# One fp32 product instead of three bf16 products for the one-hot gate matrices of a retrieval FFN, with the diagonal blocks filled by ScalarE

## The chip, the cores and the metric

The kernel runs on the 8 cores of one Trainium2 chip. Every core runs the same program on its own 512 tokens; the cores exchange nothing. The metric is device time in microseconds of the slowest core. Engines are named as in the profile: PE (TensorE, with PEld for its weight loads), DVE (VectorE), ACT (ScalarE), POOL (GpSimd) and SP (the queue that issues most DMAs).

## The reference, cut to what matters

A layer norm, a product-key FFN, an attention-like branch and the FFN again. The change touches the FFN alone, which runs twice (stages s = 0 and 1).

```
q = (x @ Wq).reshape(b, t, H, 2, DK)                     # H = 4 heads, 128 keys a side
s1, i1 = top_k(sim1, 8);  s2, i2 = top_k(sim2, 8)
final_scores, pk_idx = top_k(s1[..., :, None] + s2[..., None, :], 8)
final_indices = (i1 * 128 + i2) at pk_idx                # 32 experts of 4096 a token
hidden = silu(einsum('btd,bthkd->bthk', x, e_down[final_indices]))
hidden = hidden * relu(final_scores)
out = einsum('bthk,bthkd->btd', hidden, e_up[final_indices])
x = x + 0.5 * out
```

## The kernel before

**Dense form.** A core holds 4 tiles of 128 tokens. Tile 0 gathers its experts' rows by index (`gather`, `project`, `add`). Tiles 1 to 3 run dense: PE multiplies them with all 4096 experts, 128 experts an item, 32 items `down(s, i)` (12 matmuls of 384 columns) and then 32 items `up(s, u, d)`. Between the two, `hid` is multiplied by a gate matrix that holds, for each token and expert, the score of that expert or zero.

**The gate matrix.** For one token it is a product of two one-hot matrices over its 32 picks: `hot2` (32 picks by 128 second indices) and `hot1` (32 picks by 32 first indices, with the score in place of the one). Four tokens lie on the 128 partitions at once, 32 picks each; so `hot1` is laid out with four diagonal blocks (`q` = 0 to 3), and one product of 128x128 by 128x128 gives the gates of four tokens. A batch is 8 such products, 32 tokens; there are 4 batches a tile, 12 a stage, 24 in all. A bf16 one-hot is exact but a score is not, so the score is split into three bf16 parts, and each product is three bf16 matmuls (L1042 to L1045) that accumulate in PSUM: 24 matmuls a batch.

**Who makes what.** DVE's `merge` finds the picks of a tile in steps; steps 10 to 14 split the score into three bf16 parts. `one_hots` then makes, for each batch, `eq` (L799), `hot2` (L803), the product `s1` of `eq` with the three parts (L807), and copies `s1` into the four diagonal blocks of `hot1` (L813, four copies); merge steps of a later tile are put between these instructions, by the counts in `SHARES`. PE's `gates(s, t, b)` waits for `hot_done`. ACT's `gates_copy` (L539) copies the columns of later items out of PSUM into `hid`, and DVE's `gates_mult` (L866) multiplies those of earlier items in place.

**What sets the order.** Every engine's queue is written out by hand and runs in order. `GATES_AT` = 8, 9, 11, 13, 15, 16, 18, 20, 22, 23, 25, 27 is the item ahead of which PE runs each batch: mostly two items lie between batches, but only one between batches 0 and 1, 4 and 5, 8 and 9. ACT's loop over the items does, for item i: `gates_copy` if a batch is due, `silu(s, i)` (which waits for PE's item i, and for `tmp` slots for POOL's gate multiplications L449), then `weights_high` of item i+6 (L511, which waits for the DMA of the raw weights). `down(s, i)` needs the silu of item i-4 and the split weights of item i. POOL takes the low part of the weights (L391) and multiplies gates (L449).

Of the kernel before, what the change touches and what calls it, by code (L numbers as in the profile page):

```python
# [8 lines left out]
BF16 = mybir.dt.bfloat16  # L9
# [6 lines left out]
P = 128  # L16
# [21 lines left out]
GI = 4  # L38
GH = GB // GI
# [47 lines left out]
def build_program():  # L87
# [20 lines left out]
    with ExitStack() as ctx:  # L108
# [14 lines left out]
        hot1 = sb("hot1", [P, 2, QT, GH, 3, STEPS, GI], BF16)  # L123
        hot2 = sb("hot2", [P, 2, GH, P, GI], BF16)
        eq = sb("eq", [P, STEPS, GB], BF16)
        s1 = sb("s1", [P, 3, STEPS, GB], BF16)
        pick = sb("pick", [P, ND, 5, NG], BF16)
# [21 lines left out]

        lay_t = s64[:, 0:2, :, :].rearrange("p h a b -> p (h a b)")[:, 0:3 * NG].rearrange("p (a g) -> p a g", a=3)  # L150
        rest = s64[:, 2, :, :].rearrange("p a b -> p (a b)").rearrange("p (a g) -> p a g", a=2)
        part = sb("part", [P, 2, NG], BF16)
        stat = sb("stat", [P, NT, 12])
        iota1 = sb("iota1", [P, STEPS, GB], BF16)
        iota2 = sb("iota2", [P, P, GI], BF16)
# [56 lines left out]
        s1_done = sem("s1_done")  # L212
        hot_done = sem("hot_done")
# [35 lines left out]
        SHARES = [[7, 6, 6, 6], [4, 4, 4, 3], [0] * NB]  # L249
        NORM = 3  # L250
        MERGE = 15
        MERGE0 = 10

        MERGES = [(1, MERGE), (0, MERGE0), (2, MERGE), (3, MERGE)]
# [116 lines left out]
        def _(pool):  # L371
# [30 lines left out]
            def gather(s, k):  # L402
# [8 lines left out]
                pool.wait_ge(merge_c, merged(s, 0, MERGE0))  # L411
# [55 lines left out]
            pool.iota(iota1[:], pattern=[[1, STEPS], [0, GB]], base=0, channel_multiplier=0,  # L467
                      allow_small_or_imprecise_dtypes=True).then_inc(const_c, 1)
            pool.iota(iota2[:], pattern=[[1, P], [0, GI]], base=0, channel_multiplier=0,
# [31 lines left out]
        def _(act):  # L501
# [149 lines left out]
        def _(dve):  # L651
# [64 lines left out]
            def merge(s, t, k):  # L716
# [48 lines left out]
                elif k == 9:  # L765

                    dve.transpose(lay_t.rearrange("p a b -> p (a b)"), lay[:].rearrange("p a b -> p (a b)")).then_inc(merge_c, 1)
                elif k == 10:

                    dve.tensor_copy(part[:, 0, :], lay_t[:, 2, :])  # L770
                    dve.tensor_copy(pick[:, t - 1, 0:2, :], lay_t[:, 0:2, :]).then_inc(merge_c, 1)
                elif k == 11:
                    dve.tensor_tensor(rest[:, 0, :], lay_t[:, 2, :], part[:, 0, :], ALU.subtract)
                    dve.tensor_copy(pick[:, t - 1, 2, :], part[:, 0, :]).then_inc(merge_c, 1)
                elif k == 12:
                    dve.tensor_copy(part[:, 1, :], rest[:, 0, :]).then_inc(merge_c, 1)
                elif k == 13:
                    dve.tensor_tensor(rest[:, 1, :], rest[:, 0, :], part[:, 1, :], ALU.subtract)
                    dve.tensor_copy(pick[:, t - 1, 3, :], part[:, 1, :]).then_inc(merge_c, 1)
                elif k == 14:  # L780
                    dve.tensor_copy(pick[:, t - 1, 4, :], rest[:, 1, :]).then_inc(merge_c, 1)

            def one_hots(s, d, b):
# [19 lines left out]
                dve.tensor_tensor(hot2[:, n % 2, :, :, :], iota2[:].unsqueeze(1).to_broadcast([P, GH, P, GI]),  # L803
                                  picks[:, 1, :].rearrange("p (h g) -> p h g", g=GI).unsqueeze(2).to_broadcast([P, GH, P, GI]), ALU.is_equal)
                merge_next()
                dve.wait_ge(eq_done, n + 1)
                dve.tensor_tensor(s1[:], eq[:].unsqueeze(1).to_broadcast([P, 3, STEPS, GB]),  # L807
                                  picks[:, 2:5, :].unsqueeze(2).to_broadcast([P, 3, STEPS, GB]), ALU.mult).then_inc(s1_done, 1)
                merge_next()
                dve.wait_ge(s1_done, n + 1)  # L810
                for q in range(QT):
                    part_rows = slice(NG * q, NG * q + NG)
                    ins = dve.tensor_copy(hot1[part_rows, n % 2, q, :, :, :, :].rearrange("p h k i g -> p (k i) h g"),  # L813
                                          s1[part_rows, :, :, :].rearrange("p k i (h g) -> p (k i) h g", g=GI))
                    if q + 1 < QT:
                        merge_next()
                ins.then_inc(hot_done, 1)
# [403 lines left out]
```

## Time and profile before

| what | value |
|---|---|
| median of 3 runs | 461.38 us (459.7 to 463.39) |
| profiled execution, its own time | 461.52 us |
| its span on the slowest core (core 3) | 460.0 us |
| spans of the 8 cores | 449.1 to 460.0 us |
| busy in that span | PE 411.3, PEld 367.1, DVE 388.7, ACT 190.8, POOL 249.2 us |

The profile is of one execution. The span is that of the slowest core; 1.5 us of the time lie around it. The time of a stage is read from the first and the last matmul of that stage; a mean over the whole span mixes stages with different limits.

### The profile page before, as it was taken

How to read it: one execution, taken by the hardware profiler on the slowest of the kernel's cores; microseconds unless marked ns; L12 is line 12 of the kernel's file. 1: busy time of each engine (PE TensorE's matmuls, PEld its weight loads, DVE VectorE, ACT ScalarE, POOL GpSimd, SP SyncE). 2: the span in 40 equal slices, each digit the busy share in tenths (PEclk: the TensorE clock that was granted, in tenths of full speed). 3: DMA queues.
4: the chain of work that ended last, by engine and by line, in shares of the span. 5: the costliest groups of instructions: out<-in, count | busy, mean ns of one | idle time of the engine just before them, and what ended most of it. 6: DMA issues, size and time to landing. Idle time of an engine off the chain costs nothing.

```text
span 460.0 us, 8934 instructions; the slowest of 8 cores (449.1 to 460.0 us)
## 1 busy us (share of the span) xinstructions
PE 411.3 (89%) x2365; PEld 367.1 (80%) x2365; DVE 388.7 (85%) x984; ACT 190.8 (41%) x477; POOL 249.2 (54%) x244
## 2 busy tenths in 40 slices
PE   5798858959989979899879889899999997998887
PEld 5798748959989957677657889899999995777665
DVE  2689999997776989999976689988757699999995
ACT  2233313423332555556632314334333454556661
POOL 3957996492574569889631100103305064889872
PEclk9798958999998999999999999899999999899999
DMA  7308543573434424556660123723544333343542
GB/s 198 115 1 223 180 149 102 147 213 127 143 106 145 145 75 141 158 168 166 173 218 12 51 90 122 247 76 118 189 143 134 127 113 110 105 130 113 190 142 91
DMA packets 30066, 62.04 MB, mean 135 GB/s; under 512 B 9846, under 2 KB 10486, under 8 KB 30016
## 3 DMA queue, kind: packets, MB, share of 16 engines
q1 hardware_dynamic: 20512, 54.05, 37.2%
q0 software_dynamic: 9504, 7.41, 6.4%
q8 instruction: 20, 0.33, 0.3%
q14 instruction: 30, 0.25, 0.2%
HBM read 79.21 MB, written 9.44 MB: 193 GB/s over the span
## 4 chain that ended last, share of the span: by engine, by line
PE 43%; DVE 27%; issue 15%; DMA 9%; POOL 3%; ACT 2%; DVEq 0%; SPq 0%; ACTq 0%; POOLq 0%
PE B L996 23%; PE O L1044 12%; DMA rows<-experts,idx 6%; DVE w L874 5%; PE O L996 4%; DVE B L844 4%; DVE rows L828 2%; DVE i L697 2%; POOL hs L398 2%; DMA hid<-query_weights 2%; DVE v L688 1%; DVE hot L813 1%; DVE pos L732 1%; DMA raw<-weights 1%; DVE s L744 1%
## 5 line engine op out<-in xcount | busy, mean ns | idle before, releaser
L996 PE MATMUL O<-w,hs 128*128 128x512 f32 x576 | 139.3, 398 | 14.0 <-POOL hs L398 7.1
L996 PE MATMUL B<-xT,w 128*128 128x384 f32 x768 | 146.4, 348 | 0.0
L996 PEld LDWEIGHTS O<-w,hs 128*128 128x128 f32 x576 | 107.0, 190 | 45.1 <-issue 23.5
L996 PEld LDWEIGHTS B<-xT,w 128*128 128x128 f32 x768 | 139.3, 197 | 0.0
L412 POOL DMA_INDIRECT rows<-experts,idx x64 | 78.7, 1230 | 60.6 <-DVE s L724 38.6
L511 ACT CAST w<-raw 128x512 fp32r<-128x512 f32 x128 | 78.6, 619 | 21.0 <-DMA raw<-weights 19.5
L1044 PE MATMUL O<-hot 128*128 128x128 bf16 x576 | 72.1, 297 | 16.7 <-DVE hot L813 16.7
L1044 PEld LDWEIGHTS O<-hot 128*128 128x128 bf16 x576 | 64.4, 118 | 22.0 <-issue 21.1
L391 POOL TENSOR_TENSOR w<-raw,w 128x512 fp32r<-128x512 f32 x36 | 47.4, 1323 | 56.8 <-ACT w L511 56.4
L398 POOL TENSOR_TENSOR hs<-hid,hs 128x384 fp32r<-128x384 f32 x56 | 59.8, 1071 | 13.7 <-ACT hs L577 12.5
L874 DVE TENSOR_TENSOR w<-raw,w 128x512 fp32r<-128x512 f32 x60 | 62.0, 1033 | 2.1 <-ACT w L511 2.1
L813 DVE COPY hot<-s 32x768 bf16<-32x768 bf16 x96 | 43.8, 456 | 2.4
L449 POOL TENSOR_TENSOR hid<-hid,tmp 128x128 f32<-128x128 f32 (+1 forms) x28 | 20.8, 761 | 41.9 <-ACT hid L539 36.5
L556 ACT ACTIVATE tmp<-B 128x384 f32<-128x384 f32 (+2 forms) x46 | 18.1, 394 | 59.5 <-PE B L996 54.2
L545 ACT ACTIVATE hval<-hval 128x1 f32<-128x1 f32 x66 | 13.5, 205 | 55.4 <-DVE rows L828 55.4
L844 DVE SCALAR_TENSOR_TENSOR B<-rows,hval,B 128x512 f32<-128x512 f32 x48 | 35.7, 744 | 0.0
L866 DVE TENSOR_TENSOR hid<-hid,O 128x288 f32<-128x288 f32 (+2 forms) x24 | 16.5, 687 | 22.2 <-ACT hid L539 12.2
L828 DVE SCALAR_TENSOR_TENSOR rows<-rows,B 128x512 f32<-128x512 f32 x50 | 33.8, 676 | 1.1 <-DMA rows<-experts,idx 1.1
L539 ACT COPY hid<-O 128x736 f32<-128x736 f32 (+2 forms) x24 | 14.1, 588 | 49.5 <-PE O L1044 49.5
L996 PE MATMUL B<-xT,wq 128*128 128x256 f32 x192 | 26.9, 303 | 6.3 <-DVE xT L672 6.3
L577 ACT CAST hs<-hid 128x384 fp32r<-128x384 f32 x64 | 32.0, 504 | 0.1
L996 PEld LDWEIGHTS B<-xT,wq 128*128 128x128 f32 x192 | 26.0, 211 | 7.4 <-issue 7.4
(107 smaller groups left out, 420.5 us busy)
## 6 DMA issues: line engine op xcount, KB each, us to landing
raw<-weights SPq DMA_DIRECT2D x64, 512.0 KB, 3.9
lows<-w SPq DMA_DIRECT2D x16, 512.0 KB, 5.0
w<-lows SPq DMA_DIRECT2D x16, 512.0 KB, 4.9
xres<-x SPq DMA_DIRECT2D x4, 256.0 KB, 6.0
hid<-query_weights SPq DMA_DIRECT2D x2, 512.0 KB, 7.7
rows<-last_expert POOLq DMA_DIRECT2D x2, 512.0 KB, 4.1
rows<-experts,idx POOLq DMA_INDIRECT x64, 4.1
y<-xres SPq DMA_DIRECT2D x4, 256.0 KB, 2.0
```

What stands on the lines that cost most here:

```text
L391: pool.tensor_tensor(slot[:, L, :], raw[:, n // 2 % NR, n % 2, :], slot[:, H, :].bitcast(F32), ALU.subtract).then_inc(split_pool, 1)
L398: pool.tensor_tensor(slot[:, L, :], hid[:, u, :], slot[:, H, :].bitcast(F32), ALU.subtract).then_inc(hid_low_pool, 1)
L412: pool.indirect_dma_start(slot, None, experts_d, bass.IndirectOffsetOnAxis(ap=idx[:, k - 1:k], axis=0), bounds_check=last_expert, oob_is_e ...
L449: pool.tensor_tensor(cols, cols, tmp[:, i % NTMP, 0:a * P], ALU.mult).then_inc(gate_pool, 1)
L511: act.copy(w[:, n % NW, H, :], raw[:, p % NR, n % 2, :]).then_inc(w_high, 1)
L577: act.copy(hs[:, u % NH, H, :], hid[:, u, :]).then_inc(hid_high, 1)
L813: ins = dve.tensor_copy(hot1[part_rows, n % 2, q, :, :, :, :].rearrange("p h k i g -> p (k i) h g"), s1[part_rows, :, :, :].rearrange("p k ...
L828: dve.scalar_tensor_tensor(out=down_row, in0=down_row, scalar=1.0, in1=xs_row, op0=ALU.mult, op1=ALU.mult, accum_out=hval[:, 0, k:k + 1]). ...
L844: dve.scalar_tensor_tensor(out=sum_out, in0=up_row, scalar=hval[:, 2, k:k + 1], in1=sum_in, op0=ALU.mult, op1=ALU.add).then_inc(added, 1)
L874: dve.tensor_tensor(slot[:, L, :], raw[:, n // 2 % NR, n % 2, :], slot[:, H, :].bitcast(F32), ALU.subtract).then_inc(split_dve, 1)
L996: ins = pe.matmul(out, lhs(a), rhs(b), start=first and k == 0, stop=last and k == 2)
L1044: ins = pe.matmul(out[:, g, :], hot2[:, n % 2, g // GI, :, g % GI], hot1[:, n % 2, :, g // GI, k, :, g % GI], start=k == 0, stop=k == 2)
```

## The change

One-hot tiles, picks and scores become fp32, and the score is no longer split: merge has 10 steps instead of 15 and its transpose writes `pick` directly. `gates` does one fp32 matmul in place of three bf16 ones. DVE makes `eq`, the gated one-hot `gated1` (one multiplication for all four blocks) and `hot2`; the four copies into the diagonal blocks move to ACT, in the new `place_values`, and `SHARES` is adapted to the fewer merge steps. The one-hot tiles' constants on POOL get smaller (`iota1`, `iota2`, and the memset of `hot1`: 2048 fp32 in place of 6144 bf16).

```diff
-        hot1 = sb("hot1", [P, 2, QT, GH, 3, STEPS, GI], BF16)
-        hot2 = sb("hot2", [P, 2, GH, P, GI], BF16)
-        eq = sb("eq", [P, STEPS, GB], BF16)
-        s1 = sb("s1", [P, 3, STEPS, GB], BF16)
-        pick = sb("pick", [P, ND, 5, NG], BF16)
+        hot1 = sb("hot1", [P, 2, QT, GB, STEPS])
+        hot2 = sb("hot2", [P, 2, GB, P])
+        eq = sb("eq", [P, GB, STEPS])
+        gated1 = sb("gated1", [P, 2, GB, STEPS])
+        pick = sb("pick", [P, ND, 3, NG])
...
-        SHARES = [[7, 6, 6, 6], [4, 4, 4, 3], [0] * NB]
+        SHARES = [[5, 5, 5, 5], [3, 3, 2, 2], [0] * NB]
-        MERGE = 15
-        MERGE0 = 10
-        MERGES = [(1, MERGE), (0, MERGE0), (2, MERGE), (3, MERGE)]
+        MERGE = 10
+        MERGES = [(1, MERGE), (0, MERGE), (2, MERGE), (3, MERGE)]
...
+            def place_values(s, m):
+                n = s * BATCHES + m
+                act.wait_ge(value_done, n + 1)
+                if n >= 2:
+                    act.wait_ge(g_mm, n - 1)
+                for q in range(QT):
+                    rows_of = slice(NG * q, NG * q + NG)
+                    ins = act.copy(hot1[rows_of, n % 2, q, :, :], gated1[rows_of, n % 2, :, :])
+                ins.then_inc(placed, 1)
...
                         gates_copy(s, t, b)
+                        if t * NB + b + 1 < BATCHES:
+                            place_values(s, t * NB + b + 1)
                     silu(s, i)
                     weights_high(s * ITEMS + i + NW)
+                    if i + 1 == GATES_AT[0]:
+                        place_values(s, 0)
...
-                dve.tensor_tensor(eq[:], iota1[:], picks[:, 0, :].unsqueeze(1).to_broadcast([P, STEPS, GB]), ALU.is_equal).then_inc(eq_done, 1)
+                if n:
+                    dve.wait_ge(value_done, n)
+                dve.tensor_tensor(eq[:], iota1[:].unsqueeze(1).to_broadcast([P, GB, STEPS]),
+                                  picks[:, 0, :].unsqueeze(2).to_broadcast([P, GB, STEPS]), ALU.is_equal).then_inc(eq_done, 1)
+                merge_next()
+                dve.wait_ge(eq_done, n + 1)
+                if n >= 2:
+                    dve.wait_ge(placed, n - 1)
+                dve.tensor_tensor(gated1[:, n % 2, :, :], eq[:], picks[:, 2, :].unsqueeze(2).to_broadcast([P, GB, STEPS]),
+                                  ALU.mult).then_inc(value_done, 1)
                 merge_next()
                 if n >= 2:
                     dve.wait_ge(g_mm, n - 1)
...
+                dve.tensor_tensor(hot2[:, n % 2, :, :], iota2[:].unsqueeze(1).to_broadcast([P, GB, P]),
+                                  picks[:, 1, :].unsqueeze(2).to_broadcast([P, GB, P]), ALU.is_equal).then_inc(hot2_done, 1)
+                while following:
+                    merge_next()
...
-                pe.wait_ge(hot_done, n + 1)
+                pe.wait_ge(hot2_done, n + 1)
+                pe.wait_ge(placed, n + 1)
...
-                    for k in range(3):
-                        ins = pe.matmul(out[:, g, :], hot2[:, n % 2, g // GI, :, g % GI], hot1[:, n % 2, :, g // GI, k, :, g % GI],
-                                        start=k == 0, stop=k == 2)
+                    ins = pe.matmul(out[:, g, :], hot2[:, n % 2, g, :], hot1[:, n % 2, :, g, :], start=True, stop=True)
```

ACT's queue at the end of item 7 and the first batch of a stage, before (L558 is a silu, L511 the high part of weights, L539 `gates_copy`):

```order
L558 ACTIVATE hid<-B 128x384
L511 CAST w<-raw 128x512
L539 COPY hid<-O 128x23x4x8
L558 ACTIVATE hid<-B 128x384
L511 CAST w<-raw 128x512
```

And the same place after; L563 is the silu, L505 the weights, L533 `gates_copy`, L543 `place_values`:

```order
L563 ACTIVATE hid<-B 128x384
L505 CAST w<-raw 128x512
L543 COPY hot<-gated 32x256 x4
L533 COPY hid<-O 128x23x4x8
L543 COPY hot<-gated 32x256 x4
L563 ACTIVATE hid<-B 128x384
L505 CAST w<-raw 128x512
```

The copies of batch 0 stand behind the silu of item 7 and the weights behind that; the copies of batch n+1 stand right behind `gates_copy` of batch n and ahead of the next silu.

DVE's queue at batch 5 of a stage before, with the merge steps of tile 3 in between (L739, L744, L747, L760 to L762 are merge; L866 is `gates_mult` of batch 4):

```order
L799 TENSOR_TENSOR eq<-iota,pick 128x256
L739 TENSOR_TENSOR s<-j,iota 128x512
L803 TENSOR_TENSOR hot<-iota,pick 128x1024
L744 TENSOR_TENSOR s<-s,i 128x256 x2
L807 TENSOR_TENSOR s<-eq,pick 128x768
L747 TENSOR_REDUCE i<-s 128x64
L813 COPY hot<-s 32x96x2x4
L760 TENSOR_SCALAR clamp<-i 128x32
L761 TENSOR_SCALAR lay<-i 128x32
L762 TENSOR_SCALAR lay<-f 128x32
L813 COPY hot<-s 32x96x2x4 x3
L866 TENSOR_TENSOR hid<-hid,O 128x16x4x8
```

And after (L796 `eq`, L802 `gated1`, L807 `hot2`; L745 to L753 are merge; L858 is `gates_mult`):

```order
L796 TENSOR_TENSOR eq<-iota,pick 128x256
L745 TENSOR_SCALAR j<-pos 128x32
L746 TENSOR_SCALAR j<-pos 128x32
L802 TENSOR_TENSOR gated<-eq,pick 128x256
L748 TENSOR_TENSOR s<-j,iota 128x512
L807 TENSOR_TENSOR hot<-iota,pick 128x1024
L753 TENSOR_TENSOR s<-s,i 128x256 x2
L858 TENSOR_TENSOR hid<-hid,O 128x16x4x8
```

Three instructions make a batch's tiles where seven did, and `hot2` comes last of them; the three merge instructions L760 to L762 come a batch later.

## Rows read from the trace of the kernel before

**Rows 1.** The page, its part 1: busy us (share of the span) xinstructions.

```profile
PE 411.3 (89%) x2365; PEld 367.1 (80%) x2365; DVE 388.7 (85%) x984; ACT 190.8 (41%) x477; POOL 249.2 (54%) x244
```

**Rows 2.** Timeline of PE, stage 1 down: start, us, instruction, [idle before <-releaser].

```profile
275.37 16.81 PE L996 MATMUL B<-xT,w 128*128 128x384 f32 x96
293.94 2.99 PE L1044 MATMUL O<-hot 128*128 128x128 bf16 x24 [1.76 <-DVE hot L813]
...
300.28 3.01 PE L1044 MATMUL O<-hot 128*128 128x128 bf16 x24
303.03 4.45 PE L996 MATMUL B<-xT,w 128*128 128x384 f32 x24
307.32 3.01 PE L1044 MATMUL O<-hot 128*128 128x128 bf16 x24
...
366.44 3.00 PE L1044 MATMUL O<-hot 128*128 128x128 bf16 x24
```

**Rows 3.** Timeline of PE, stage 0 down.

```profile
62.90 2.98 PE L1044 MATMUL O<-hot 128*128 128x128 bf16 x24 [7.48 <-DVE hot L813]
...
92.17 3.00 PE L1044 MATMUL O<-hot 128*128 128x128 bf16 x24
...
101.94 2.99 PE L1044 MATMUL O<-hot 128*128 128x128 bf16 x24 [4.65 <-DVE hot L813]
...
136.59 2.99 PE L1044 MATMUL O<-hot 128*128 128x128 bf16 x24 [1.17 <-DVE hot L813]
139.34 5.99 PE L996 MATMUL B<-xT,w 128*128 128x384 f32 x24
145.16 3.01 PE L1044 MATMUL O<-hot 128*128 128x128 bf16 x24
```

**Rows 4.** Timeline of PE: 4 fp32 products (L1117); 16 at the start (L1131).

```profile
243.45 1.16 PE L1117 MATMUL B<-hid 128*128 128x128 f32 x8
244.44 0.60 PE L1100 MATMUL B<-ident,hid 128*128 128x128 f32 x4
...
2.85 5.43 PE L1131 MATMUL O<-ident 128*128 128x128 f32 x32 [2.85 <-POOL ident L376]
```

**Rows 5.** Timeline of DVE, stage 1: pick and batch 0, batch 2, an fp32 addition.

```profile
285.55 0.26 DVE L767 STREAM_TRANSPOSE s<-lay 128x96 f32<-128x96 f32 x1
...
287.63 0.29 DVE L799 TENSOR_TENSOR eq<-iota,pick 128x256 bf16<-128x256 bf16 x1
...
301.94 0.68 DVE L803 TENSOR_TENSOR hot<-iota,pick 128x1024 bf16<-128x1024 bf16 x1
302.54 0.68 DVE L739 TENSOR_TENSOR s<-j,iota 128x512 bf16<-128x512 uint32 x1
303.14 0.55 DVE L807 TENSOR_TENSOR s<-eq,pick 128x768 bf16<-128x768 bf16 x1
...
311.87 0.42 DVE L724 TENSOR_TENSOR s<-v 128x256 f32<-128x256 f32 x1
```

**Rows 6.** Tile `hot`, the copies L813: duration ns min/median/max, first and last start.

```profile
L813 DVE COPY hot<-s x96: 329/352/2127, 56.8 to 365.2; 32x768 bf16<-32x768 bf16 x96
```

**Rows 7.** Timeline of ACT, stage 1.

```profile
292.66 0.61 ACT L511 CAST w<-raw 128x512 fp32r<-128x512 f32 x1
...
303.37 0.77 ACT L539 COPY hid<-O 128x736 f32<-128x736 f32 x1 [1.84 <-PE O L1044]
...
305.67 0.38 ACT L558 ACTIVATE hid<-B 128x256 f32<-128x256 f32 x1
305.93 0.62 ACT L511 CAST w<-raw 128x512 fp32r<-128x512 f32 x1
```

**Rows 8.** Timeline of ACT, stage 0: ahead of batch 0 and of batch 4's copy.

```profile
59.86 0.61 ACT L511 CAST w<-raw 128x512 fp32r<-128x512 f32 x1
...
94.19 0.28 ACT L556 ACTIVATE tmp<-B 128x128 f32<-128x128 f32 x1 [2.78 <-POOL hid L449]
...
95.26 0.59 ACT L539 COPY hid<-O 128x512 f32<-128x512 f32 x1
```

More of the change, by code:

```diff
@@ L37 @@
 GB = 8
-GI = 4
-GH = GB // GI
 NB = NG // GB
@@ L148, in build_program @@
         lay = sb("lay", [P, 3, HK])
-        lay_t = s64[:, 0:2, :, :].rearrange("p h a b -> p (h a b)")[:, 0:3 * NG].rearrange("p (a g) -> p a g", a=3)
-        rest = s64[:, 2, :, :].rearrange("p a b -> p (a b)").rearrange("p (a g) -> p a g", a=2)
-        part = sb("part", [P, 2, NG], BF16)
         stat = sb("stat", [P, NT, 12])
-        iota1 = sb("iota1", [P, STEPS, GB], BF16)
-        iota2 = sb("iota2", [P, P, GI], BF16)
+        iota1 = sb("iota1", [P, STEPS])
+        iota2 = sb("iota2", [P, P])
         iota8 = sb("iota8", [P, TOP], BF16)
@@ L211, in build_program @@
         eq_done = sem("eq_done")
-        s1_done = sem("s1_done")
-        hot_done = sem("hot_done")
+        value_done = sem("value_done")
+        hot2_done = sem("hot2_done")
+        placed = sem("placed")
         g_mm = sem("g_mm")
@@ L410, in gather @@
                     return
-                pool.wait_ge(merge_c, merged(s, 0, MERGE0))
+                pool.wait_ge(merge_c, merged(s, 0, MERGE))
                 pool.indirect_dma_start(slot, None, experts_d, bass.IndirectOffsetOnAxis(ap=idx[:, k - 1:k], axis=0),
@@ L466, in _ @@
             query_weights_low(2)
-            pool.iota(iota1[:], pattern=[[1, STEPS], [0, GB]], base=0, channel_multiplier=0,
+            pool.iota(iota1[:], pattern=[[1, STEPS]], base=0, channel_multiplier=0,
                       allow_small_or_imprecise_dtypes=True).then_inc(const_c, 1)
-            pool.iota(iota2[:], pattern=[[1, P], [0, GI]], base=0, channel_multiplier=0,
+            pool.iota(iota2[:], pattern=[[1, P]], base=0, channel_multiplier=0,
                       allow_small_or_imprecise_dtypes=True).then_inc(const_c, 1)
@@ L545, in pick_hidden @@
                 act.activation(hval[:, 1, k:k + 1], hval[:, 0, k:k + 1], ACT.Silu).then_inc(pick_silu, 1)
-                act.wait_ge(merge_c, merged(s, 0, MERGE0))
+                act.wait_ge(merge_c, merged(s, 0, MERGE))
                 act.wait_ge(pick_silu, n + 1)
@@ L765, in merge @@
                 elif k == 9:
[L767 to L781, printed above, removed]
+                    dve.transpose(pick[:, t - 1, :, :].rearrange("p a b -> p (a b)"), lay[:].rearrange("p a b -> p (a b)")).then_inc(merge_c, 1)
             def one_hots(s, d, b):
@@ L802, in one_hots @@
                     dve.wait_ge(g_mm, n - 1)
[L803 to L817, printed above, removed]
-                merge_next()
+                dve.tensor_tensor(hot2[:, n % 2, :, :], iota2[:].unsqueeze(1).to_broadcast([P, GB, P]),
+                                  picks[:, 1, :].unsqueeze(2).to_broadcast([P, GB, P]), ALU.is_equal).then_inc(hot2_done, 1)
+                while following:
+                    merge_next()
             def project(s, k):
```

## The prediction

> **What bounds the kernel now.** The page comes first: PE is the busiest engine and DVE close behind it [rows 1], but a mean over the span does not say which of them ends last where the change lies, so I read the timeline of PE in the two down phases, where all 24 batches of gates run. In stage 1 [rows 2] only batch 0 waits (1.76 us, for DVE's last copy into `hot1`); from there PE goes from item to batch to item without an idle entry, and from the start of the first batch to that of the last it takes 366.44 - 293.94 = 72.50 us. There PE is the bound, and a batch costs it 303.03 - 300.28 = 2.75 us, 0.115 us for each of 24 matmuls; two items and the hand-over then take 4.29 us until 307.32. In stage 0 [rows 3] the same 12 batches and 19 items take 145.16 - 62.90 = 82.26 us, 9.76 us more: there PE waits for DVE again and again (4.65 us ahead of batch 5, 1.17 us ahead of batch 10), and an item pair behind such a wait is stretched (5.99 us at 139.34 against 4.45 us in stage 1). So the change has two things to win: PE time in every batch, and DVE's lateness in stage 0. The up phases (the rest of each stage) hold no gates and are left as they are.
>
> **PE: 24 batches.** Each batch loses 24 bf16 matmuls and gets 8 fp32 matmuls of the same 128x128 by 128x128 shape. The trace has this operation: `branch_diagonal` multiplies fp32 tiles of just this shape, 4 products in 244.44 - 243.45 = 0.99 us from start to start, each written as two records [rows 4], so 0.2475 us a product and 1.98 us a batch. The nearest row on the other side is the warm-up, 16 products in 5.43 us, 0.34 us each and 2.71 us a batch, which is almost the bf16 price; it is the first work of an engine that stood idle. I take 1.98 us, since the gates run inside a stream of matmuls like `branch_diagonal`, and keep 2.71 us for the range. That gives 0.77 us a batch, 18.5 us for 24 if all of it is on the path; in stage 1 it is (nothing else makes PE wait there), 12 x 0.77 = 9.2 us.
>
> The rule that speaks against this is in the Trainium skill, "FP8 and Floating Point Precision", section "TensorE Precision Notes": a true fp32 product takes four passes through the array, where the three bf16 parts take one each. The trace shows two records and 0.2475 us a product, less than three bf16 matmuls at 0.115 us, so by the trace the passes are not the price; at that price a pass the rule would give 477 us, the slower rival below.
>
> **ACT: the four copies.** No row shows an fp32 copy of 32 partitions by 256 elements within SBUF. Below it stands the silu of 256 elements out of PSUM, 305.93 - 305.67 = 0.26 us from start to start; above it the 512-element cast within SBUF, 0.61 us with nothing overlapped [rows 7]. So four take 1.04 to 2.44 us; I take 1.3 us, nearer the first, since ACT's instructions overlap in these rows. ACT is 41% busy [rows 1] and has the room, but its queue is in order, so the place matters. For batch 0 the copies stand behind the silu of item 7 and the weights of item 13. In stage 1 that cast ends at 292.66 + 0.61 = 293.27 us [rows 7]; with 1.3 us of copies and 0.1 us to hand over PE starts at 294.7 instead of 293.94: **0.7 us lost**. The five merge steps less that DVE does ahead of L799 (287.63 us [rows 5]) are worth nothing there, because ACT is now late. In stage 0 the cast of item 13 ends at 59.86 + 0.61 = 60.47 us [rows 8]; so PE starts at 61.9 instead of 62.90: **1.0 us won**, however early DVE is.
>
> For the other batches, `place_values` of batch n+1 follows `gates_copy` of batch n, which costs at most 0.77 us [rows 7]. Copy and placing then take about 0.7 + 1.3 + 0.1 = 2.1 us behind the end of batch n. PE has two items in between (4.2 us) 16 times out of 22, and one (2.1 us, from 16.81 us for 8 items [rows 2]) ahead of batches 1, 5 and 9. So the placing is hidden by the items, at the three close pairs of each stage just so; without that cover it would cost 1.3 us a batch. What is queued behind a waiting placement are the next silu and the next weight cast; PE needs that silu three items later and that weight six items later, so 1.3 us of delay reach nobody. In stage 0 ACT itself is sometimes late behind POOL: the silu ahead of batch 4's copy waited for POOL's gate multiplication, and that copy started at 95.26 us [rows 8], only 0.1 us after batch 4 itself was over (92.17 + 3.00 us [rows 3]). With PE's batch 0.77 us shorter, this chain no longer hides: about 0.9 us of PE wait ahead of batch 5, and some 0.4 us ahead of batch 9 by the same pattern.
>
> **DVE: seven instructions become three, five merge steps fall away.** fp32 prices: 256 elements 0.42 us, 512 elements 0.68 us [rows 5]; by that slope 1024 elements take 1.2 us. So a batch needs 0.42 + 0.42 + 1.2 = 2.04 us where it needed 0.29 + 0.68 + 0.55 + 4 x 0.352 = 2.93 us by the undisturbed rows [rows 5, 6]. `hot2` alone gets dearer, 0.68 to 1.2 us, but the four copies go. In stage 0 single copies took up to 2.1 us against a median of 0.35 us [rows 6], while POOL worked; the new instructions, with two SBUF inputs, may be hit as well, so I count on no more than that the removed work took its own delays with it. In stage 1 all this is worth nothing, as DVE is not the bound there. In stage 0, ahead of batch 5, the tiles of six batches cost DVE 6 x 0.9 = 5.3 us less, and the five merge steps of tile 2 another 1.8 us (from the transposition's end at 285.81 to L799 at 287.63 in stage 1 [rows 5]); against that stand the 4.65 us of waiting and PE's coming 1.0 + 5 x 0.77 = 4.9 us earlier. That leaves 2.4 us, of which the delays of the removed copies take most: I keep 1 us. Of the 9.76 us by which stage 0 is worse than stage 1, I leave 3.5 us: 1.3 us for ACT behind POOL (above), 1 us for DVE at batch 5, 1.2 us of slower matmuls behind such a wait. Bounds: 0 (nothing left) and 9.76 us (all comes back).
>
> **POOL and the queues.** The smaller memset and iotas come ahead of the first weights, which wait for ACT anyway. No DMA moves in the program. The weights arrive fast enough: 8 items without gates ran at 2.1 us each in stage 1 [rows 2], so a pair of items needs 4.2 us of supply where the new batch period is 6.3 us. The extra wait in PE's queue (two semaphores for one) costs nothing to speak of, 24 times.
>
> **The sum.** Against the profiled execution's 461.5 us (0.1 us from the median):
> - stage 0, first batch: -1.0 us;
> - stage 0, first to last batch: 72.5 - 11 x 0.77 + 3.5 = 67.5 us instead of 82.26, -14.8 us; the last batch itself -0.8 us;
> - stage 1, first batch +0.7 us; 12 batches -9.2 us.
>
> Together -25.1 us: **436 us**. With the bounds of stage 0's rest it is 433 to 443 us.
>
> **The rivals.**
> - *Stage 0 keeps its waits.* DVE's fp32 instructions are held up while POOL works just as the copies were, or ACT behind POOL takes DVE's place, and the 9.76 us stay. Only PE's share is won: 436.4 + 6.3 = 443 us. For it: copies of up to 2.1 us [rows 6] and the wait for POOL [rows 8]; against it: less DVE work.
> - *ACT's copies become the bound.* If a copy takes 0.61 us, the hand-over is 3.2 us and PE waits 1.1 us at the 6 close pairs, each wait followed by an item pair slowed by 1.5 us as at 139.34 [rows 3], and 1.1 us more at both first batches: 6 x 2.6 + 2.2 = 18 us, 454 us.
> - *fp32 at the warm-up's price.* 2.71 us a batch: PE wins 0.04 us a batch, stage 0's 6.3 us remain: about 454 us.
> - *Slower: fp32 in four passes, each at the price of a bf16 matmul.* 8 x 4 x 0.115 = 3.68 us a batch, +0.93 us, 24 times +22 us, less the 6.3 us of stage 0 and 0.3 us at the first batches: 477 us. It decides from 0.345 us a product on; `branch_diagonal` at 0.2475 us speaks against it, the warm-up at 0.34 us is not far below.
> - *Nothing arrives.* The down phases shorten, but the up phases, where PE waits for DVE and the gathers, lose as much: 461 us. Nothing in these rows links the two, as the gathers are issued by item.
>
> **How the numbers follow.** A run of this kernel tells a change of about 1% (4.6 us) from none. Chances: the forecast with its bounds short of the first rival (429 to 441 us) 0.69; stage 0 keeps its waits 0.14; ACT's copies 0.06; warm-up price 0.04; nothing arrives 0.04; slower 0.03. Faster by over 1%: 0.69 + 0.14 + 0.06 + 0.04 = 0.93; same 0.04; slower 0.03. The range reaches from 429 us to 447 us. The lower end is stage 0's rest gone (433 us), the copies at their lower bound at the two first batches (0.5 us), and no slowed items behind these (1.4 us each: 72.50 us in stage 1 against 11 x 7.04 - 3 x 2.1 = 71.1 us). The upper end lies past the first rival.
>
> **What would show it.** `gates` as 16 records a batch, 2.0 us from its start to the next item's; stage 1 from first to last batch in about 64.0 us without idle entries; in stage 0 about 67.5 us; PE's first batch released by ACT's copies, near 61.9 us in stage 0, and 0.7 us later than before in stage 1; ACT's copies 1.3 us for four; `hot2` near 1.2 us on DVE. I am wrong if the fp32 product takes over 0.3 us in the stream, if ACT's copies release PE in most batches, or if stage 0 stays 10 us longer than stage 1.

## The result and the profile after

The changed kernel takes 446.99 us (median of 4 runs, 446.15 to 448.88) against 460.54 us for the kernel before beside it (4 runs, 459.45 to 463.39): ratio 0.9701, 95% interval 0.9653 to 0.9749, so 3% faster. That is 13.5 us where the forecast had 25, and the time lies 0.01 us inside the upper end of its range. The profiled execution took 448.88 us, with a span of 447.3 us on core 2, its slowest. In the experiments some executions had cores at a lower granted clock for a stretch, which widens the ranges given: without them e1 took 449.87 and 453.0 us, e4 438.0 us and e8 429.98 and 432.52 us. The stage times below are means over the eight cores of each profiled execution, of e4 over cores 2 to 5.

The page's part 1, the answer to [rows 1]: PE lost 22 us of work and DVE 33, and ACT got 38.

```profile
PE 389.0 (87%) x2173; PEld 345.1 (77%) x2173; DVE 355.3 (79%) x840; ACT 228.4 (51%) x573; POOL 245.7 (55%) x244
```

The timeline of PE in stage 1 (start, us, instruction, idle before and its releaser), the answer to [rows 2]; the second fence is core 0 of the same execution, where the steady rows follow each other.

```profile
270.26 16.81 PE L988 MATMUL B<-xT,w 128*128 128x384 f32 x96
289.96 3.61 PE L1036 MATMUL O<-hot 128*128 128x128 f32 x16 [2.88 <-ACT hot L543]
...
296.35 2.02 PE L1036 MATMUL O<-hot 128*128 128x128 f32 x16 [0.66 <-ACT hot L543]
...
353.78 2.02 PE L1036 MATMUL O<-hot 128*128 128x128 f32 x16 [0.60 <-DVE hid L858]
```

```profile
283.04 3.00 PE L1036 MATMUL O<-hot 128*128 128x128 f32 x16 [2.88 <-ACT hot L543]
285.70 3.06 PE L988 MATMUL B<-xT,w 128*128 128x384 f32 x12
...
300.81 1.95 PE L1036 MATMUL O<-hot 128*128 128x128 f32 x16
302.51 4.41 PE L988 MATMUL B<-xT,w 128*128 128x384 f32 x24
306.75 1.95 PE L1036 MATMUL O<-hot 128*128 128x128 f32 x16
```

A batch in the stream takes 302.51 - 300.81 = 1.70 us, 0.2125 us a product, 1.05 us less than before. But there are idle entries now where [rows 2] had none behind batch 0, and the first batch and the item behind it are slow (3.00 and 3.06 us, against 1.95 and 2.33 us). The granted clock over these two and the next batch is 0.81, and 1.00 in the steady stretch (windows of core 0; the number behind POOL's is the clock):

```profile
283.00:292.00 9.00, 8.88 (x52) 8.62 (x53) 2.48 (x9) 4.55 (x9) 1.06 (x1) 0.81 0.33 120
300.81:306.75 5.94, 5.94 (x41) 5.94 (x41) 4.96 (x17) 4.52 (x11) 2.83 (x5) 1.00 0.53 178
```

PE in stage 0, the answer to [rows 3]: ACT's copies stand where DVE's stood, and late in the stage a wait for DVE's gate multiplication.

```profile
63.03 3.75 PE L1036 MATMUL O<-hot 128*128 128x128 f32 x16 [10.23 <-ACT hot L543]
...
95.71 3.58 PE L1036 MATMUL O<-hot 128*128 128x128 f32 x16 [2.29 <-ACT hot L543]
...
120.75 2.02 PE L1036 MATMUL O<-hot 128*128 128x128 f32 x16 [1.50 <-ACT hot L543]
...
135.92 3.22 PE L1036 MATMUL O<-hot 128*128 128x128 f32 x16 [2.10 <-DVE hid L858]
```

ACT in stage 0 (the answer to [rows 7, 8]). The copies of batch 0 stand behind a cast that waits for its DMA; later ones wait for DVE's product `gated1`, and a silu waits for POOL, as before. Four copies take 1.64 us and do not overlap.

```profile
59.73 0.62 ACT L505 CAST w<-raw 128x512 fp32r<-128x512 f32 x1 [4.30 <-DMA raw<-weights]
...
61.15 1.64 ACT L543 COPY hot<-gated 32x256 f32<-32x256 f32 x4
...
87.34 1.65 ACT L543 COPY hot<-gated 32x256 f32<-32x256 f32 x4 [2.03 <-DVE gated L802]
...
92.40 0.28 ACT L561 ACTIVATE tmp<-B 128x128 f32<-128x128 f32 x1 [2.19 <-POOL hid L443]
```

Both engines' rows around the product of batch 2 (one timeline of all engines). The product takes 0.41 us elsewhere; here POOL's remainder lies inside it, and 1.79 is 0.41 and POOL's 1.28 us, and 0.1:

```profile
70.74 0.43 DVE L796 TENSOR_TENSOR eq<-iota,pick 128x256 f32<-128x256 f32 x1
...
71.43 1.79 DVE L802 TENSOR_TENSOR gated<-eq,pick 128x256 f32<-128x256 f32 x1
71.65 1.28 POOL L385 TENSOR_TENSOR w<-raw,w 128x512 fp32r<-128x512 f32 x1
```

The engines from the first to the last batch, stage 0 and stage 1 (windows: stretch, us, then busy us of PE, PEld, DVE, ACT and POOL, clock, DMA share, GB/s). The same 97 instructions cost DVE 54.0 us beside 49.1 us of POOL, and 39.7 us beside 15.8 us:

```profile
63.03:135.92 72.89, 64.95 (x404) 62.96 (x405) 54.04 (x97) 43.19 (x108) 49.12 (x55) 0.94 0.53 162
289.96:353.78 63.82, 61.98 (x405) 60.64 (x405) 39.70 (x97) 43.30 (x108) 15.77 (x19) 0.97 0.46 151
```

The stages of all kernels that ran, in us (means over the cores). "First" is from the first down item to the first batch, "batches" from the first batch's start to the last's, the time is the median.

| kernel | stage 0: first | batches | stage 1: first | batches | time |
|---|---|---|---|---|---|
| before | 25.84 | 80.35 | 18.56 | 72.23 | 460.54 |
| after | 26.05 | 72.74 | 19.70 | 63.45 | 446.99 |
| e1 copies on DVE | 20.18 | 88.46 | 16.65 | 62.76 | 455.23 |
| e2 one copy | 24.87 | 68.83 | 18.46 | 59.26 | 434.13 |
| e3 POOL light | 22.28 | 63.76 | 19.70 | 63.22 | 432.11 |
| e4 copies of batch 0 early | 20.47 | 74.88 | 16.65 | 62.02 | 442.65 |
| e5 gates first on POOL | 25.97 | 70.86 | 19.70 | 63.33 | 443.45 |
| e6 values a batch ahead | 25.36 | 69.44 | 19.94 | 62.45 | 441.31 |
| e7 remainders on DVE | 26.33 | 70.38 | 19.70 | 63.42 | 444.43 |
| e8 copies a batch ahead | 20.27 | 72.36 | 16.67 | 59.17 | 433.64 |
| e9 e8 and e5 | 20.40 | 71.26 | 16.65 | 59.17 | 434.07 |
| e10 before, POOL light | 20.35 | 72.38 | 18.56 | 72.25 | 446.65 |
| e11 e8, POOL light | 18.29 | 60.24 | 16.65 | 59.17 | 418.04 |
| e12 e8 and e7 | 20.58 | 70.31 | 16.65 | 59.17 | 431.73 |

So stage 0 still takes 72.74 - 63.45 = 9.3 us more than stage 1 from first to last batch (before: 80.35 - 72.23 = 8.1 us); the forecast left 3.5 us. Theory 1 was that the new hop over ACT makes it; theory 2, its rival, that POOL's work does, whatever engine copies.

### The profile page after: what moved, and what is told of

The parts are those of the page before. It is cut to its first block, busy times and chain, and to the rows that moved or that the text cites. A ratio compares the mean times of both kernels' runs of the same rounds, so it can differ in the third digit from the quotient of the medians.

```text
span 447.3 us, 8563 instructions; the slowest of 8 cores (437.5 to 447.3 us)
## 1 busy us (share of the span) xinstructions
PE 389.0 (87%) x2173; PEld 345.1 (77%) x2173; DVE 355.3 (79%) x840; ACT 228.4 (51%) x573; POOL 245.7 (55%) x244
## 4 chain that ended last, share of the span: by engine, by line
PE 39%; DVE 17%; issue 15%; DMA 12%; ACT 8%; POOL 7%; DVEq 0%; ACTq 0%; SPq 0%; POOLq 0%
PE B L988 22%; PE O L1036 8%; DMA rows<-experts,idx 6%; PE O L988 5%; DMA raw<-weights 4%; DVE w L866 4%; DVE rows L820 3%; DVE B L836 3%; ACT w L505 3%; POOL hs L392 3%; ACT hot L543 3%; DMA hid<-query_weights 2%; POOL w L385 2%; DVE gated L802 1%; PE O L1100 1%
## 5 line engine op out<-in xcount | busy, mean ns | idle before, releaser
L988 PEld LDWEIGHTS O<-w,hs 128*128 128x128 f32 x576 | 105.6, 188 | 48.6 <-issue 27.4
L988 PE MATMUL B<-xT,w 128*128 128x384 f32 x768 | 141.2, 340 | 0.0
L988 PEld LDWEIGHTS B<-xT,w 128*128 128x128 f32 x768 | 133.9, 190 | 0.1
L505 ACT CAST w<-raw 128x512 fp32r<-128x512 f32 x128 | 78.3, 616 | 26.2 <-DMA raw<-weights 17.9
L385 POOL TENSOR_TENSOR w<-raw,w 128x512 fp32r<-128x512 f32 x36 | 49.2, 1378 | 49.8 <-ACT w L505 49.4
L1036 PE MATMUL O<-hot 128*128 128x128 f32 x384 | 53.8, 300 | 22.9 <-ACT hot L543 19.1
L1036 PEld LDWEIGHTS O<-hot 128*128 128x128 f32 x384 | 51.0, 212 | 26.8 <-issue 26.8
L866 DVE TENSOR_TENSOR w<-raw,w 128x512 fp32r<-128x512 f32 x60 | 60.6, 1011 | 2.5 <-ACT w L505 2.5
L543 ACT COPY hot<-gated 32x256 f32<-32x256 f32 x96 | 38.7, 403 | 17.1 <-DVE gated L802 16.2
L858 DVE TENSOR_TENSOR hid<-hid,O 128x288 f32<-128x288 f32 (+2 forms) x24 | 16.3, 680 | 36.9 <-ACT hid L563 29.1
L807 DVE TENSOR_TENSOR hot<-iota,pick 128x1024 f32<-128x1024 f32 x24 | 31.1, 1295 | 0.0
L836 DVE SCALAR_TENSOR_TENSOR acc<-rows,hval,acc 128x512 f32<-128x512 f32 x14 | 21.2, 1511 | 12.4 <-ACT hval L553 12.4
```

Of the source, the lines that this page charges most:

```text
L385: pool.tensor_tensor(slot[:, L, :], raw[:, n // 2 % NR, n % 2, :], slot[:, H, :].bitcast(F32), ALU.subtract).then_inc(split_pool, 1)
L505: act.copy(w[:, n % NW, H, :], raw[:, p % NR, n % 2, :]).then_inc(w_high, 1)
L543: ins = act.copy(hot1[rows_of, n % 2, q, :, :], gated1[rows_of, n % 2, :, :])
L807: dve.tensor_tensor(hot2[:, n % 2, :, :], iota2[:].unsqueeze(1).to_broadcast([P, GB, P]), picks[:, 1, :].unsqueeze(2).to_broadcast([P, GB, ...
L836: dve.scalar_tensor_tensor(out=sum_out, in0=up_row, scalar=hval[:, 2, k:k + 1], in1=sum_in, op0=ALU.mult, op1=ALU.add).then_inc(added, 1)
L866: dve.tensor_tensor(slot[:, L, :], raw[:, n // 2 % NR, n % 2, :], slot[:, H, :].bitcast(F32), ALU.subtract).then_inc(split_dve, 1)
```

## The experiments

**e1: the copies back on DVE.** In place of `place_values`, behind `hot2` in `one_hots`:

```diff
+                merge_next()
+                dve.wait_ge(value_done, n + 1)
+                for q in range(QT):
+                    rows_of = slice(NG * q, NG * q + NG)
+                    ins = dve.tensor_copy(hot1[rows_of, n % 2, q, :, :], gated1[rows_of, n % 2, :, :])
+                ins.then_inc(placed, 1)
```

> The change with one part undone: VectorE makes the four copies into the diagonal blocks (behind hot2 and one merge step), ScalarE makes none; the fp32 products stay. Theory 1 (the hop over ScalarE): the batches of stage 0 wait because a batch's copies stand in ScalarE's ordered queue, behind VectorE's product and ahead of the silus and of hval. Then, first to last batch, stage 0 falls from 72.7 us (mean of the cores) below 70 us, no batch waits for ScalarE's copies, both first batches start earlier (stage 1: 19.7 us after the first down item becomes 17 to 17.5 us; stage 0: some 6 us earlier, as the copies no longer stand behind a weight cast that waits for its DMA), and the time is 434 to 440 us. Theory 2 (POOL): the waits come from VectorE's instructions, stretched while POOL works, and from ScalarE's silus waiting for POOL's gate; the hop is harmless. Then VectorE has more to do (2.04 us and four copies of at least 0.25 us a batch), stage 0 takes 74 to 78 us from first to last batch, and what the first batches win is about lost: 444 to 450 us. Stage 1 from first to last batch stays at 63 to 64 us under both.

Measured: 455.23 us (449.87 to 464.76), and stage 0 takes 88.46 us, beyond what either theory had. The first batches start as early as expected or earlier (16.65 us in stage 1). Without the hop stage 0 is 15.7 us longer; that speaks against theory 1 but does not exclude it, since DVE also got more work. The copies of `hot` by line and shape in stage 0 (62 to 135 us) and stage 1 (285 to 345 us), busy us and mean ns:

```profile
L809 DVE COPY hot<-gated 32x256 f32<-32x256 f32 x36 | 20.8, 578 | 0.4
...
L809 DVE COPY hot<-gated 32x256 f32<-32x256 f32 x40 | 13.1, 327 | 0.4
```

The same copy costs 0.33 us in stage 1 and 0.58 us beside POOL, with a longest of 3.76 us. On ACT it took 0.398 to 0.408 us wherever it ran. So what the change did right in stage 0 was to move these copies off DVE.

**e2: one copy of four on ACT.**

```diff
-                for q in range(QT):
+                for q in range(1):
```

> The change with one of the four copies per batch on ScalarE; the other three diagonal blocks are not filled, so the gates of three in four tokens are left out. This takes 1.23 us of the 1.64 us out of the hop and leaves its place in the queue and its wait for VectorE. Theory 1: the copies are in series with VectorE's product and the silus, stage 0 falls from 72.7 us by 0.5 to 1 us for each of the eight batches that wait, to 66 to 69 us, both first batches start 1.2 us earlier: 438 to 442 us. Theory 2: only the first batches gain, 444 to 445 us.

Measured: 434.13 us (432.48 to 445.08), ratio 0.9376 (0.9265 to 0.9488), less than either theory had. Stage 0 takes 68.8 us, as theory 1 expected; so ACT's 1.23 us do count there, 3.9 us in all. Neither theory expected that stage 1 falls too, from 63.45 to 59.26 us. Its batches were not bound by PE alone, and the hop costs 4.2 us there. As both stages gain alike, the excess of stage 0 stays at 68.83 - 59.26 = 9.6 us: the length of the hop is not its cause.

**e3: POOL's remainders made for 8 columns.**

```diff
+                cols = slice(0, 8) if NW <= n < STEPS else slice(0, 512)
-                pool.tensor_tensor(slot[:, L, :], raw[:, n // 2 % NR, n % 2, :], slot[:, H, :].bitcast(F32),
+                pool.tensor_tensor(slot[:, L, cols], raw[:, n // 2 % NR, n % 2, cols], slot[:, H, cols].bitcast(F32),
```

> The change with POOL's remainders of the weights of items 6 to 31 of stage 0 (1.38 us each) made for 8 of 512 columns, so that the other columns keep an older remainder. POOL is then nearly idle beside the batches of stage 0. Theory 2: stage 0 falls from 72.7 us to 64 to 66 us from first to last batch, as stage 1, 439 to 441 us in all. Theory 1: VectorE's stretched instructions and ScalarE's waits for POOL shorten, but the waits for VectorE's product ahead of the copies stay: 69 to 72 us, 443 to 446 us.

Measured: 432.11 us, ratio 0.9348 (0.9268 to 0.9427), less than either theory had; the first batch of stage 0 also comes 3.8 us earlier. Stage 0 takes 63.76 us and is as short as stage 1 (63.22 us): theory 2. Two groups of DVE by line (after above, e3 below; both 62 to 135 us), and in the last line the window of e3 from its first to its last batch:

```profile
L802 DVE TENSOR_TENSOR gated<-eq,pick 128x256 f32<-128x256 f32 x10 | 8.4, 838 | 0.7 <-DVE eq L796 0.7
...
L858 DVE TENSOR_TENSOR hid<-hid,O 128x512 f32<-128x512 f32 x4 | 2.7, 680 | 2.1 <-ACT hid L533 1.3 <-ACT hid L563 0.8
```

```profile
L803 DVE TENSOR_TENSOR gated<-eq,pick 128x256 f32<-128x256 f32 x10 | 4.2, 421 | 0.8 <-DVE eq L797 0.7
...
L859 DVE TENSOR_TENSOR hid<-hid,O 128x512 f32<-128x512 f32 x4 | 2.7, 686 | 9.3 <-ACT hid L534 5.4 <-ACT hid L564 3.9
...
60.60:124.50 63.90, 61.91 (x404) 60.51 (x404) 37.90 (x97) 43.32 (x108) 24.26 (x50) 0.97 0.60 181
```

DVE's product falls from 838 to 421 ns, its 97 instructions from 54.0 to 37.9 us. The gate multiplication, which reads one operand from PSUM (`O`), takes the same with and without POOL (680 and 686 ns). The rows of after show it at one place: the gate multiplication runs through beside a remainder, and `eq`, with its inputs in SBUF, takes 1.14 us beside the same remainder, where its mean in e3 is 418 ns.

```profile
96.21 0.69 DVE L858 TENSOR_TENSOR hid<-hid,O 128x512 f32<-128x512 f32 x1 [0.76 <-ACT hid L563]
96.38 1.28 POOL L385 TENSOR_TENSOR w<-raw,w 128x512 fp32r<-128x512 f32 x1
96.81 1.14 DVE L796 TENSOR_TENSOR eq<-iota,pick 128x256 f32<-128x256 f32 x1
```

So what stretches is work with its inputs in SBUF, where it meets a remainder. It goes the other way too: `hot2` took its usual 1.22 us at 114.48, and the remainder that started inside it, at 114.85, took 1.98 us where 1.28 is usual. In the mean `hot2` hardly changes, 1235 ns in after and 1211 ns in e3.

The Trainium skill says of this, in "SBUF — State Buffer", section "Terms", that VectorE and GpSimd share a pair of SBUF ports, which one of them holds for a whole instruction while the other stands still. The trace agrees in the sum: 1.79 us for a 0.41 us product around a 1.28 us remainder. Which of the two held the ports first it does not show, as the product's row starts 0.22 us ahead of the remainder's.

**e4: the copies of batch 0 two items earlier.**

```diff
-                    if i + 1 == GATES_AT[0]:
+                    if i + 1 == GATES_AT[0] - 2:
                         place_values(s, 0)
```

> The change with ScalarE's copies of batch 0 two items earlier in its queue in each stage (behind item 5 and the cast for item 11). In stage 1 VectorE's tile hot2 is ready at 283.7 us and PE has its 8 items until 287.1 us, so batch 0 starts 17.0 us after the first down item instead of 19.7: 2.7 us won. In stage 0 the copies no longer stand behind two casts that wait for the DMA of the weights; batch 0 starts near 56.8 us instead of 63.0. Theory 1: all later work moves with it, so that first to last batch stays at 72 to 73.5 us, and the time is 438 to 440 us. Rival: the weights' DMAs or POOL set the pace of stage 0, the later batches start no earlier, first to last batch grows to 76 to 79 us, and only stage 1's 2.7 us are left: 444 us.

Measured: 442.65 us (438.0 to 443.81), ratio 0.9527 (0.939 to 0.9663). Stage 1 starts its batches 3.0 us earlier and, without the pause ahead of them, takes another 1.4 us less. In stage 0 the first batch comes 5.6 us earlier, but the batches then take 74.9 us (73.4 to 76.7) against after's 72.7: of 5.6 us, about 3.4 stay. That lies between theory 1's 72 to 73.5 us and the rival's 76 to 79 us, and 438.0 us is theory 1's time; this run does not decide between them.

**e5 to e7: three ways in which POOL's work could cost it, one at a time.** e5 swaps two calls on POOL:

```diff
+                    gates_of(s, i)
                     if i + NW not in DVE_ITEMS and (s == 0 or i + NW >= STEPS):
                         weights_low(s * ITEMS + i + NW)
-                    gates_of(s, i)
```

> The change with two calls swapped on POOL in the down phases: the gate multiplications of an item come ahead of the remainder of the weights, which waits for ScalarE's cast. This tells two ways apart in which POOL's remainders can cost stage 0 its 9 us. Theory 2b: ScalarE's silus wait for a gate multiplication that stands behind a remainder (2.19 us at 92.40 and 2.97 us at 117.62), and all behind them is late. Then these two waits go, and first to last batch in stage 0 falls from 72.7 to 67 to 69 us, 441 to 443 us in all. Theory 2a: VectorE's instructions with all operands in SBUF are stretched while POOL works, and the product for ScalarE's copies comes late by that; then stage 0 stays at 71.5 to 73 us, 445 to 447 us.

Measured: 443.45 us, ratio 0.9628 (0.9576 to 0.9679), stage 0 70.86 us. The wait of 2.19 us is gone and that of 2.97 is 0.87 us, yet only 1.9 us come of it: this lies between the two expectations, and ACT's waits for DVE's product (up to 3.50 us) stay.

e6 splits `one_hots`, so that `eq` and `gated1` come a batch ahead:

```diff
+                if not (d or b):
+                    values(s, 0)
...
                                   picks[:, 1, :].unsqueeze(2).to_broadcast([P, GB, P]), ALU.is_equal).then_inc(hot2_done, 1)
                 while following:
                     merge_next()
+                if d * NB + b + 1 < BATCHES:
+                    values(s, d * NB + b + 1)
```

> The change with eq and the product with the scores (gated1) of batch n+1 made by VectorE behind hot2 of batch n, so one batch ahead; ScalarE's copies keep their place. Theory 2a: what a stretched VectorE delays is mainly the product that ScalarE's copies wait for (16.2 us of ScalarE's idle time); with a batch of lead these waits go, and first to last batch in stage 0 falls from 72.7 to 67 to 69 us, 441 to 443 us in all. Theory 2b: the silus behind POOL hold the chain, 72 us and more, 446 to 447 us. A third way: hot2 itself comes late from VectorE, and PE's waits only change their name, 70 to 72 us.

Measured: 441.31 us, ratio 0.9582 (0.9501 to 0.9662), stage 0 69.44 us: between theory 2a (whose time it is) and the third way. The waits are the third way's: PE waits for `hot2` from DVE instead (0.30 to 1.48 us, four batches of stage 0), and ACT still for POOL (2.16 and 3.08 us).

e7 moves 19 remainders to DVE, and takes them off POOL:

```diff
+EXTRA = list(range(GATES_AT[0] + NW, GATES_AT[-1] + NW))
...
                     if n >= EARLY:
                         project(s, n - EARLY)
+                    if s == 0 and n:
+                        for i in range(GATES_AT[n - 1], GATES_AT[n]):
+                            weights_low(i + NW)
```

> The change with the remainders of the weights of items 14 to 32 of stage 0 made by VectorE (128x512, some 0.7 us each by the additions of the same size, 13 us in all) instead of POOL. Nothing is left out of the computation; POOL is quiet beside the batches. Theory 2 (a or b): VectorE is no longer stretched and ScalarE no longer waits for POOL, which is worth more than the 13 us; first to last batch in stage 0 falls from 72.7 to 64 to 67 us, 439 to 442 us in all. Rival: it was only the amount of work and its order; VectorE's queue now holds the remainders back, the weights' buffers come free late, and stage 0 takes 72 us and more, 447 to 452 us.

Measured: 444.43 us, ratio 0.965 (0.9597 to 0.9703), stage 0 70.38 us, between the two. A remainder takes 0.69 us on DVE, half of POOL's time, but in DVE's ordered queue it waits for ACT's casts (0.30 to 1.29 us, six times), and ACT waits for the product behind it (up to 3.55 us). So the remainders cost time on DVE too, by waits of another kind.

**e8: all copies beside PE's work.** e6 and e4, and in ACT's queue:

```diff
-                        gates_copy(s, t, b)
                         if t * NB + b + 1 < BATCHES:
                             place_values(s, t * NB + b + 1)
+                        gates_copy(s, t, b)
```

> The change with e6's lead of VectorE, e4's early copies of batch 0, and ScalarE's copies of batch n+1 ahead of its copy of batch n's gates out of PSUM, so that they run while PE makes batch n. POOL's work is as it was. In stage 1 the copies then lie beside PE's work altogether: first batch 16.65 us after the first down item (19.7), first to last batch 59.3 us as with one copy (63.45). In stage 0 the first batch starts some 6 us earlier; theory 2a leaves stage 0 waiting for hot2 only, first to last batch 66 to 70 us, 430 to 434 us in all; theory 2b 72 to 76 us, 436 to 440 us.

Measured: 433.64 us (429.98 to 438.25; before beside it 460.31). Stage 1 is as expected, 16.67 and 59.17 us: the hop is hidden, and no idle entry is left there. Its timeline of PE, and the window with the clock at 1.00:

```profile
278.69 1.95 PE L1046 MATMUL O<-hot 128*128 128x128 f32 x16
280.39 2.33 PE L998 MATMUL B<-xT,w 128*128 128x384 f32 x12
282.56 1.95 PE L1046 MATMUL O<-hot 128*128 128x128 f32 x16
...
280.00:292.00 12.00, 12.00 (x84) 12.00 (x83) 10.80 (x36) 9.98 (x23) 1.08 (x1) 1.00 0.62 207
```

Stage 0 takes 72.36 us and not 66 to 70, though the time is within theory 2a's range: by the stage, theory 2a alone is not enough. ACT's casts now wait for the DMA of the weights, and a silu for POOL (timeline of ACT):

```profile
68.31 0.62 ACT L505 CAST w<-raw 128x512 fp32r<-128x512 f32 x1 [4.05 <-DMA raw<-weights]
...
76.46 0.62 ACT L505 CAST w<-raw 128x512 fp32r<-128x512 f32 x1 [3.63 <-DMA raw<-weights]
...
89.87 0.28 ACT L561 ACTIVATE tmp<-B 128x128 f32<-128x128 f32 x1 [3.07 <-POOL hid L443]
```

A load is issued when the remainders made from its buffer's old weights are done (`load`), and SP issues three loads 8.2 to 8.8 us apart here (55.64, 64.42, 72.59), later ones 4.0 to 6.1 us. That suggests a third way, call it 2c: POOL frees the weights' buffers late. How much it costs by itself is not shown, since each remainder waits in turn for ACT's cast.

**e9 to e12.** e9 is e8 with e5's edit, e10 the kernel before with e3's, e11 e8 with e3's, e12 e8 with e7's.

> e8 with e5's swap on POOL (gate multiplications ahead of remainders). e8's PE still waited in stage 0, behind ScalarE, which waited for POOL's gate (3.07 us at 89.87, 2.77 us at 115.44) and, up to 82.73, for the DMAs of the weights. Theory 2b holds what was left: stage 0 from first to last batch falls from 72.4 to 67 to 70 us, 429 to 431 us in all. Rival, supply: the weights' buffers, freed by POOL's remainders, set the pace of the first five batches, and the later ones only fill the time: 71 to 73 us, 433 us.

Measured: 434.07 us, ratio 0.9455 (0.9376 to 0.9533), stage 0 71.26 us: the rival, supply, by the stage's time. ACT waits for POOL no more, but for the weights' DMA up to 5.13 us.

> The kernel before with e3's edit: POOL's remainders of the weights of items 6 to 31 of stage 0 made for 8 of 512 columns, the other columns keep an older remainder. It tells whether the 9.76 us by which stage 0 was worse than stage 1 before the change had the same cause. If POOL's work was the cause there too: first to last batch in stage 0 falls from 80.35 us (mean of the cores) to 72 to 73 us, as stage 1 (72.2), and the first batch starts some 3 us earlier as in e3: 448 to 451 us. If it was VectorE's own amount of work, as the prediction had it (the removed copies take their delays with them): 77 us and more, 455 us or more.

Measured: 446.65 us, ratio 0.9732 (0.9698 to 0.9767). Stage 0 takes 72.38 us, as stage 1 (72.25): POOL's remainders made the whole of that excess before the change too. Behind the first batch PE waits there for no other engine, though DVE has its old amount of work. The time is 1.35 us below the expected range; the first batch of stage 0 comes 5.5 us earlier where 3 were expected.

> e8 with e3's edit (POOL's remainders of items 6 to 31 of stage 0 for 8 of 512 columns, the other columns keep an older remainder). If POOL's remainders hold all that is left in stage 0, by whatever way, first to last batch falls from 72.4 us to 59.2 us, as in stage 1 of e8, and the time is 419 to 421 us. If the DMAs of the weights can't keep up with that pace by themselves, 62 to 67 us, 423 to 428 us.

Measured: 418.04 us, ratio 0.9115 (0.9064 to 0.9167), stage 0 60.24 us, the first of the two. The first three loads of that stretch are now issued 4.4 to 4.5 us apart (57.23, 61.66, 66.14), and later ones 5.7 to 6.7 us, so the DMAs can keep up.

> e8 with e7's move: the remainders of items 14 to 32 of stage 0 on VectorE instead of POOL, nothing left out. If VectorE, no longer stretched, has room for them: first to last batch in stage 0 falls from 72.4 us to 64 to 68 us, 426 to 430 us in all, faster than e8. Rival: VectorE waits in order for ScalarE's casts ahead of each remainder, so that its lead is gone, and ScalarE's copies wait again: 70 to 74 us, 433 us or more.

Measured: 431.73 us (430.31 to 436.92), ratio 0.9383 (0.9337 to 0.9429), stage 0 70.31 us: in the rival's range, while the time lies between the two. It computes all and beats both kernels, by 3.3% against after when both are taken against before (0.9383 / 0.9701). Between e8 and e12 these runs do not decide.

## Why the prediction was right and where not

The sign was right, and 446.99 us is in the range by 0.01 us, which is luck: the upper end was put past the first rival, which had a chance of 0.14, and the forecast of 436 us was 11 us too low. By its steps, with the sum over the stages from the table and the timelines:

| step | forecast | measured |
|---|---|---|
| stage 0, first batch | -1.0 | +0.2 |
| stage 0, first to last batch | -14.8 | -7.6 |
| stage 0, last batch to the branch | -0.8 | +0.7 |
| stage 1, first batch | +0.7 | +1.1 |
| stage 1, first to last batch | -8.5 | -8.8 |
| stage 1, last batch to the end | -0.8 | +0.2 |

(Forecasts are against core 3, measurements are means over the cores.)

**The step that failed** is the one on DVE: "I count on no more than that the removed work took its own delays with it", with 3.5 us left of 9.76. The excess of stage 0 was not DVE's amount of work but POOL's remainders: e10 takes it away in the kernel before and leaves DVE's work as it was. The change did take the work from DVE, by the undisturbed rows 5.3 us in six batches, and the excess stayed, 9.3 us. What happened is the first rival, "Stage 0 keeps its waits", by both ways that it named (instructions held up while POOL works, ACT behind POOL) and probably one that it had not, the buffers. Its 443 us and the 4.1 us of the first batches and the last ones missed in the table make 447. "The weights arrive fast enough" was read from stage 1; in stage 0 ACT waited for their DMA (4.30 us ahead of batch 0). I had the evidence in [rows 6], copies of up to 2.1 us against 0.35, and the wait in [rows 8], and priced them as a tail, not as the pace of the stage. Of the prediction's signs of being wrong, the last was nearly met: stage 0 stayed 9.3 us longer than stage 1, where the sign was 10. How the 9 us divide between stretched instructions, silus behind POOL and late buffers stays open: e5, e6 and e7 each took away one and got 1.9, 3.3 and 2.4 us, and in each the next wait took its place.

**PE's price** was too high, on the safe side: 0.2475 us a product forecast, 0.2125 measured, 1.05 us a batch saved instead of 0.77. `branch_diagonal` has only 4 products to measure on [rows 4]. The rivals at 0.34 us and at four times the bf16 price are excluded. Why one fp32 product costs less than three bf16 ones is open. An item's matmul takes 4.24 / 24 = 0.177 us for 384 columns (306.75 - 302.51 above), so 0.059 us for 128 as an estimate: the bf16 product at 0.115 us was dear beside it, and four times 0.059 us is 0.236 us, not far from 0.2125. The bf16 one-hots were read at every fourth element (`g % GI`) and the fp32 ones are not; bf16 without that step was not tried.

**ACT's copies**: 1.64 us instead of 1.3, within the bounds, because they do not overlap. The step "hidden by the items, at the three close pairs of each stage just so" failed: PE waits there for the copies, and behind the late first batch its granted clock is lower. e2 and e8 price it at 4.2 and 4.3 us in stage 1's batches, and e8 at 3.0 us ahead of them.

**Stage 1's 64.0 us came out at 63.45 for the wrong reasons**: the cheaper product alone gives 59.1 us (8 periods of 1.70 + 4.24 and 3 of 1.70 + 2.17; e8 measured 59.17), and the hop gives 4.3 back. Two misses cancelled.

**The first batch of stage 0**, -1.0 forecast: the copies' 0.35 us more, and a cast of item 13 that started later (60.64 against 59.86 us, on another core), behind one that waited for its DMA. It was right that DVE's lead is worth nothing there; e4 shows that the place in ACT's queue held 5.6 us.

**The last batches** gave nothing to the time, where 1.6 us were counted: from the last batch to the end of stage 1 it is 90.30 us before and 90.48 after, with a cheaper batch in it. So something other than the batch sets the end of that phase. PE's waits in it are for `hs` from POOL and DVE (up to 2.06 us); this was not tried.

## What to carry to other kernels

An engine that waits in one stage and not in the next, with the same work in both, is slowed by something that only the first stage has: look for the other engine that is busy there, and compare the mean time of one instruction by shape in both stages before counting on less work to cure it. An operation handed to another engine can cost more by its place in that engine's queue than by its duration (5.6 us at the first batch of stage 0 for 1.64 us of copies); put it where that engine would wait anyway, a batch ahead (59.2 us for 63.5 here). When two errors of a forecast can cancel, as a price and a wait in one period, read the bare period from one undisturbed pair of rows.

## What the runs showed of the hardware

- An fp32 product of 128x128 by 128x128 costs 0.2125 us in the stream, 1.85 of the kernel's bf16 products at 0.115 us; the granted clock is 1.00 in both.
- The Trainium skill's four passes ("FP8 and Floating Point Precision", section "TensorE Precision Notes") would make 0.46 us of it at that bf16 price; the trace disagrees with the price. It does not tell the number of passes: each product shows as two records.
- ACT's copy of 32x256 fp32 within SBUF takes 0.41 us from start to start, undisturbed by POOL; DVE's takes 0.26 to 0.33 us, and 0.58 us in the mean beside POOL.
- Behind a pause of 2.9 us, the first batch of stage 1 and the item after it took 1.05 and 0.7 us longer, at a granted clock of 0.81; in e8, without the pause, they took 1.95 and 2.33 us.
